# Five of seven layer-1 blocks in halves on TensorE, two pairs of buffers for them, and GpSimd's adds ordered behind VectorE's rests

### Which function is being tuned?

```python
e = stack([tbl_f[ids[:, f]] for f in range(40)], axis=1)      # (1024, 40, 16)
x = e
for k in (k0, k1, k2):                                        # (128,40,40), (128,128,40), (128,128,40)
    x = einsum('bhd,bmd,ohm->bod', x, e, k)
    outputs.append(sum(x, axis=-1))
h = concatenate([concatenate(outputs, axis=1), dense_ctx], axis=1)
h = maximum(h @ W_top1 + b_top1, 0); h = maximum(h @ W_top2 + b_top2, 0)
y = h @ W_top3                                                # (1024, 1)
```

### Which lines change?

Two more blocks, 0 and 5, go to TensorE in two parts. The parts have two buffers each instead of one (`room`). Each rounding and each rest stands ahead of a step of its own; those of block 0 are a group earlier than the others'. Five of GpSimd's adds of a group now wait for one of VectorE's rests. The sums that GpSimd and VectorE make have 2 buffers instead of 4. Two products and two blocks have moved by one or two steps, and the SBUF tensors are allocated in another order.

```diff
-ACCS = 4
+ACCS = 2
-PRODUCT_AT = [None, 1, 1, 11, 11, 21, 21]
-SPLIT = (2, 4, 6)
+PRODUCT_AT = [None, 3, 3, 11, 11, 21, 21]
+SPLIT = {0: (36, 39, 1), 2: (5, 9, 0), 4: (15, 19, 1), 5: (24, 27, 0), 6: (26, 29, 1)}
+ADD_BEHIND = {(0, 3): 2, (1, 3): 4, (2, 2): 5, (2, 3): 6, (3, 3): 0}
+HALVES = 2
+BLOCK_AT = [3, 8, 13, 18, 23, 30, 33]
-ROUND_AT = [5, 15, 25]
-REST_AT = [9, 19, 29]
-BLOCK_AT = [2, 8, 13, 18, 23, 28, 33]
...
-        prodH = sb("prodH", [PR, NG], f32r, align=LINE)
-        prodL = sb("prodL", [PR, NG], f32r, align=LINE)
+        prodH = sb("prodH", [PR, HALVES, NG], f32r, align=LINE)
+        prodL = sb("prodL", [PR, HALVES, NG], f32r, align=LINE)
...
+        def splits(S, j):
+            return len(SPLIT) * (S - EARLY) + list(SPLIT).index(j) + 1
+
+        def used_before(S, j):
+            same = [i for i in SPLIT if SPLIT[i][2] == SPLIT[j][2]]
+            k = same.index(j)
+            return BLOCKS * S + same[k - 1] + 1 - (0 if k else BLOCKS)
...
                     for i in range(1, ABANKS):
+                        if (c, i) in ADD_BEHIND:
+                            j = ADD_BEHIND[c, i]
+                            of = g + 1 if j else g + 2
+                            if (nxt if j else nxt2) and not is_early(T, of):
+                                To, go = group_at(T, of)
+                                pool.wait_ge(prod_rest, splits(To * GROUPS + go, j))
                         pool.wait_ge(act_done, ABANKS * K + i + 1)
...
-            def product_rest(T, g, k):
+            def product_rest(T, g, j):
...
-                dve.wait_ge(prod_high, len(SPLIT) * (S - EARLY) + k + 1)
-                dve.tensor_tensor(prodL[:, :], prod[:, SPLIT[k], :], prodH[:, :].bitcast(f32),
+                room = SPLIT[j][2]
+                dve.wait_ge(prod_high, splits(S, j))
+                dve.tensor_tensor(prodL[:, room, :], prod[:, j, :], prodH[:, room, :].bitcast(f32),
                                   ALU.subtract).then_inc(prod_rest, 1)
...
-            def round_product(T, g, k):
+            def round_product(T, g, j):
...
-                n = len(SPLIT) * (S - EARLY) + k
-                act.wait_ge(prod_ready, BLOCKS * S + SPLIT[k] + 1)
-                if due(n):
-
-                    act.wait_ge(prod_used, BLOCKS * (S if k else S - 1) + SPLIT[k - 1] + 1)
-                act.activation(prodH[:, :], prod[:, SPLIT[k], :], ACT.Copy).then_inc(prod_high, 1)
+                act.wait_ge(prod_ready, BLOCKS * S + j + 1)
+                act.wait_ge(prod_used, used_before(S, j))
+                act.activation(prodH[:, SPLIT[j][2], :], prod[:, j, :], ACT.Copy
+                               ).then_inc(prod_high, 1)
...
-                    pe.wait_ge(prod_rest, len(SPLIT) * (S - EARLY) + k + 1)
-                    pe.matmul(pX1[:, :], wS[:, k, 0, :], prodH[:, :], start=False, stop=False)
-                    pe.matmul(pX1[:, :], wS[:, k, 1, :], prodH[:, :], start=False, stop=False)
-                    pe.matmul(pX1[:, :], wS[:, k, 0, :], prodL[:, :], start=False,
+                    pe.wait_ge(prod_rest, splits(S, j))
+                    pe.matmul(pX1[:, :], wS[:, k, 0, :], prodH[:, room, :], start=j == 0, stop=False)
+                    pe.matmul(pX1[:, :], wS[:, k, 1, :], prodH[:, room, :], start=False, stop=False)
+                    pe.matmul(pX1[:, :], wS[:, k, 0, :], prodL[:, room, :], start=False,
                               stop=j == BLOCKS - 1).then_inc(prod_used, 1)
```

More of the change, by code:

```diff
@@ L104, in sem @@
             return ctx.enter_context(nc.semaphore(name))
[L106 to L109, removed]
         ident = sb("ident", [128, 128])
-        mask = sb("mask", [128, CHUNK_B])
         w0 = sb("w0", [PR, BLOCKS, H], align=LINE)
@@ L115, in build @@
         k2 = sb("k2", [H, M, H], align=LINE)
-        b1 = sb("b1", [128, 4])
-        b2 = sb("b2", [128, 2])
         w1 = sb("w1", [128, 3, 512])
         w2 = sb("w2", [128, 4, 256])
-        w3 = sb("w3", [128, 2])
         mixed = sb("mixed", [128, B])
@@ L133, in build @@
         wS = sb("wS", [PR, len(SPLIT), 2, H], f32r, align=LINE)
-        prodH = sb("prodH", [PR, NG], f32r, align=LINE)
-        prodL = sb("prodL", [PR, NG], f32r, align=LINE)
-        eT = sb("eT", [128, 2, CHUNKS, M])
+        prodH = sb("prodH", [PR, HALVES, NG], f32r, align=LINE)
+        prodL = sb("prodL", [PR, HALVES, NG], f32r, align=LINE)
         eRep = sb("eRep", [PR, 2, NG], align=LINE)
@@ L144, in build @@
         x2 = sb("x2", [128, 2, H], align=LINE)
-        eBlk = sb("eBlk", [128, CHUNKS, CHUNK_B, GM], align=LINE)
         G = sb("G", [H, 2, GM, TILE_B], align=LINE)
@@ L151, in build @@
         h2 = sb("h2", [128, 2, PIECE])
+        eBlk = sb("eBlk", [128, CHUNKS, CHUNK_B, GM], align=LINE)
+        eT = sb("eT", [128, 2, CHUNKS, M])
+        idx_all = sb("idx_all", [128, ALL_GROUPS * FIELDS], i32)
+        off = sb("off", [128, FIELDS], i32)
+        idx = sb("idx", [128, 2, FIELDS], i32)
+        rows = sb("rows", [128, 2, FIELDS, D])
+        mask = sb("mask", [128, CHUNK_B])
+        b1 = sb("b1", [128, 4])
+        b2 = sb("b2", [128, 2])
+        w3 = sb("w3", [128, 2])
         Gflat = G[:, :, :, :].rearrange("p a m b -> p (a m b)")
@@ L412, in fetch, with group @@
                     lambda q=q: gather(idx[:, g % 2, q:q + 1], g % 2, q) for q in range(FIELDS)]
-            def group(T, g, work, first):
+            def group(T, g, work, first, nxt, nxt2):
                 slots = CHUNKS * ADDS - first
@@ L442, in tile @@
                         n = FETCH_FIRST + sum(FETCHES[:g])
-                        group(T, g, ahead[n:n + FETCHES[g]], ADDS if g == 0 else 0)
+                        group(T, g, ahead[n:n + FETCHES[g]], ADDS if g == 0 else 0, True, True)
                     else:
-                        group(T, g, fetch(T, g + 3) if not last or g == 0 else [], 0)
+                        group(T, g, fetch(T, g + 3) if not last or g == 0 else [], 0,
+                              not last or g < GROUPS - 1, not last or g < GROUPS - 2)
             pool.wait_ge(idx_in, 32)
@@ L545, in group @@
                     if not is_early(T, g + 1):
-                        for k in range(len(SPLIT)):
-                            others.append((REST_AT[k], lambda k=k: product_rest(T, g + 1, k)))
+                        for j in SPLIT:
+                            if j:
+                                others.append((SPLIT[j][1], lambda j=j: product_rest(T, g + 1, j)))
                     others.append((X_LOW_LATE if late else X_LOW, lambda: x_low(T, g + 1)))
@@ L552, in group @@
                                    lambda: product(T, g + 2, 0)))
+                    if not is_early(T, g + 2):
+                        others.append((SPLIT[0][1], lambda: product_rest(T, g + 2, 0)))
                 in_steps(bank_work, others)
@@ L664, in activate, with group @@
                 a.then_inc(mlp_act, 1)
-            def group(T, g, nxt, zero, last):
+            def group(T, g, nxt, nxt2, zero, last):
                 def bank_work(s):
@@ L700, in group @@
                     if not is_early(T, g + 1):
-                        for k in range(len(SPLIT)):
-                            others.append((ROUND_AT[k], lambda k=k: round_product(T, g + 1, k)))
+                        for j in SPLIT:
+                            if j:
+                                others.append((SPLIT[j][0], lambda j=j: round_product(T, g + 1, j)))
+                if nxt2 and not is_early(T, g + 2):
+                    others.append((SPLIT[0][0], lambda: round_product(T, g + 2, 0)))
                 if last:
@@ L711, in tile @@
                 for g in range(GROUPS):
-                    group(T, g, not (last and g == GROUPS - 1), is_tile(T, 0), last)
+                    group(T, g, not (last and g == GROUPS - 1), not last or g < GROUPS - 2,
+                          is_tile(T, 0), last)
             copy_eT(0, 0)
@@ L750, in add_block @@
                 if j in SPLIT and not is_early(T, g):
-                    k = SPLIT.index(j)
+                    k, room = list(SPLIT).index(j), SPLIT[j][2]
                     if isinstance(T, int) and S == EARLY:
                         pe.wait_ge(wS_ready, 1)
-                    pe.wait_ge(prod_rest, len(SPLIT) * (S - EARLY) + k + 1)
-                    pe.matmul(pX1[:, :], wS[:, k, 0, :], prodH[:, :], start=False, stop=False)
-                    pe.matmul(pX1[:, :], wS[:, k, 1, :], prodH[:, :], start=False, stop=False)
-                    pe.matmul(pX1[:, :], wS[:, k, 0, :], prodL[:, :], start=False,
+                    pe.wait_ge(prod_rest, splits(S, j))
+                    pe.matmul(pX1[:, :], wS[:, k, 0, :], prodH[:, room, :], start=j == 0, stop=False)
+                    pe.matmul(pX1[:, :], wS[:, k, 1, :], prodH[:, room, :], start=False, stop=False)
+                    pe.matmul(pX1[:, :], wS[:, k, 0, :], prodL[:, room, :], start=False,
                               stop=j == BLOCKS - 1).then_inc(prod_used, 1)
```

### Where does the old version spend its time?

One profiled execution on the slowest core, in us unless ns is written; L12 is line 12 of the kernel. 1 busy time (PEld: TensorE's weight loads), 2 busy tenths in 40 slices (PEclk: granted clock), 3 DMA queues, 4 the chain that ended last, 5 costly groups with the idle time before them and its releaser, 6 DMA issues.

```text
span 1309.1 us, 25812 instructions
## 1 busy us (share of the span) xinstructions
PE 1269.3 (97%) x5632; PEld 991.0 (76%) x5632; DVE 1149.7 (88%) x3072; ACT 857.8 (66%) x2890; POOL 1026.0 (78%) x867
## 2 busy tenths in 40 slices
PE   1899999999999999999999999999999999999999
PEld 1577777777777777777777777777777777887787
DVE  3589899999999999999999999999999998787664
ACT  2466676676666767676776666766767766665562
POOL 7798888888888888888888888888888888653441
PEclk9899999999999999999999999999999999999999
DMA  6353222222222222222222222222222222220000
GB/s 180 94 189 80 68 69 72 64 65 58 63 48 67 72 68 62 64 62 47 61 69 71 64 63 57 55 54 68 72 64 64 57 64 47 65 55 17 3 3 1
DMA packets 136341, 84.07 MB, mean 64 GB/s; under 512 B 94176, under 2 KB 104672, under 8 KB 135969
## 3 DMA queue, kind: packets, MB, share of 16 engines
q1 hardware_dynamic: 125984, 80.28, 22.4%
q0 software_dynamic: 10240, 2.64, 2.7%
HBM read 76.31 MB, written 3.94 MB: 61 GB/s over the span
## 4 chain that ended last, share of the span: by engine, by line
PE 90%; DVE 4%; POOL 3%; issue 2%; ACT 0%; DMA 0%; SPq 0%; POOLq 0%; ACTq 0%
PE Y L876 21%; PE Y L878 21%; PE Y L877 21%; PE pX L760 8%; PE pG L772 5%; PE pP L784 5%; DVE acc L521 2%; POOL rows L397 2%; PE pX L755 1%; PE pX L756 1%; PE pX L757 1%; DVE prod L478 1%; PE pP L826 1%; PE pG L784 1%; PE pP L820 1%
## 5 line engine op out<-in xcount | busy, mean ns | idle before, releaser
L679 ACT ACTIVATE scaled<-Y,eT 128x128 f32<-128x128 f32 x2560 | 732.0, 371 | 399.4 <-PE Y L878 384.0
L521 DVE SCALAR_TENSOR_TENSOR acc<-Y,eT,acc 128x128 f32<-128x128 f32 x2560 | 698.7, 339 | 111.1 <-PE Y L878 95.5
L876 PE MATMUL Y<-k1H,xH 128*128 128x512 f32 x1280 | 596.2, 466 | 5.6 <-DVE acc L521 3.1
L429 POOL TENSOR_TENSOR acc<-acc,scaled 128x512 f32<-128x512 f32 x384 | 499.1, 1300 | 103.0 <-ACT scaled L679 93.9
L878 PE MATMUL Y<-k1H,xL 128*128 128x512 f32 x1280 | 502.8, 393 | 0.0
L877 PE MATMUL Y<-k1L,xH 128*128 128x512 f32 x1280 | 502.1, 392 | 0.0
L397 POOL DMA_INDIRECT rows<-in_table,idx x300 | 326.5, 1088 | 50.5 <-issue 26.1
L876 PEld LDWEIGHTS Y<-k1H,xH 128*128 128x128 f32 x1280 | 241.6, 189 | 84.7 <-DVE acc L521 22.8
L877 PEld LDWEIGHTS Y<-k1L,xH 128*128 128x128 f32 x1280 | 242.5, 189 | 72.5 <-issue 31.3
L878 PEld LDWEIGHTS Y<-k1H,xL 128*128 128x128 f32 x1280 | 240.6, 188 | 54.7
L425 POOL TENSOR_TENSOR acc<-scaled 128x512 f32<-128x512 f32 x128 | 169.4, 1324 | 96.8 <-ACT scaled L679 95.7
(11 more groups left out here) (81 smaller groups left out, 451.1 us busy)
## 6 DMA issues: line engine op xcount, KB each, us to landing
prod<-e SPq DMA_DIRECT2D x224, 240.0 KB
eRep<-e SPq DMA_DIRECT2D x32, 240.0 KB
rows<-in_table,idx POOLq DMA_INDIRECT x300
eBlk<-eT SPq DMA_DIRECT2D x256, 10.0 KB
e<-rows SPq DMA_DIRECT2D x192, 20.0 KB, 1.6
G<-in_k SPq DMA_DIRECT2D x1, 2560.0 KB, 12.3
mixed<-e SPq DMA_DIRECT2D x64, 40.0 KB
k<-in_k SPq DMA_DIRECT2D x1, 2560.0 KB, 10.6
```

Source lines behind the costliest of these rows:

```text
L429: pool.tensor_tensor(total, total, scaled[:, i, :], ALU.add).then_inc(add_done, 1)
L521: dve.scalar_tensor_tensor(total, Y[s % RING][:, q * H:(q + 1) * H], eT[:, g % 2, c, m:m + 1], total, ALU.mult, ALU.add).then_inc(stt_done, 1)
L679: o = act.activation(scaled[:, a, q * H:(q + 1) * H], Y[s % RING][:, q * H:(q + 1) * H], ACT.Copy, scale=eT[:, g % 2, c, m:m + 1])
L876: pe.matmul(y_, xH[:, half, x], k1H[:, w], start=True, stop=False)
```

### How fast was the old version?

| what | value |
|---|---|
| time, median of 3 runs | 1307.77 us (1307.11 to 1310.62) |
| profiled execution | 1311.0 us, span 1309.1 us, granted TensorE clock 0.997 |
| PE busy | 1269.3 us, 97% |
| DVE (VectorE) busy | 1149.7 us, 88% |
| POOL (GpSimd) busy | 1026.0 us, 78% |
| ACT (ScalarE) busy | 857.8 us, 66% |
| chain that ended last | PE 90%, DVE 4%, POOL 3%, issue 2% |

### What was predicted before the run?

The prediction took TensorE to bound the kernel: 1307.8 - 9.5 (halved blocks) + 1 (new short waits, longer weight split) = 1299.3 us, with 1296 to 1309 us in 8 of 10 cases.

### What happened to the run time?

Slower: a run takes 12.6% more time than it did.

The changed kernel took 1473.85 us (1470.26 to 1476.18, median of 5 runs) against 1309.33 us for the kernel before: a ratio of 1.1258, with a 95% interval of 1.1241 to 1.1275. It is slower by 164.5 us, where about 9 us of gain had been forecast. The profiled execution has a span of 1470.4 us.

What follows compares the result with a forecast made beforehand.

Steps and rivals of the forecast that it cites:

- TensorE bounds the kernel, so what shortens its stream counts: TensorE, busy 97% with 5.6 us of waiting before first matmuls, sets the time unless another engine starts to hold it.
- Two more halved blocks save 0.17 us each: On TensorE: a halved block takes 0.93 us against 1.10 for fp32; 56 x 0.17 = 9.5 us saved.
- Ordered rests get short: VectorE's rests, kept off GpSimd's adds, take 0.66 us, not 1.48; five a group cost 3.3 us, against 4.4 for three.
- GpSimd pays with late adds, but has 8 us free in a group: On GpSimd: five adds a group start up to 1.5 us later each, with about 8 us free of 40.
- 1 us for new short waits: Loss set against the gain: 1 us for new short waits and the longer split of weights at the start.
- The two sum buffers suffice: Two buffers are enough, since the sum of two chunks back is read about 1 us before GpSimd starts the next.
- The way to the other side: Late adds hold VectorE's first fold, then TensorE's banks, 0.6 us a group, 17 us: about 1315 us; chance of slower 0.12.

### Why was the prediction wrong?

The forecast was 1299.3 us, faster by some 9 us; measured were 1473.85 us, slower by 164.5 us. In short words: a product is VectorE's multiplication of a block, a rounding is ScalarE's copy of it in fp32r, a rest is what VectorE has left of the product behind the rounding; GpSimd's adds and VectorE's folds sum up the steps that TensorE has made.

The main cause of the loss is that VectorE's products, which read two tensors of SBUF, were pushed into the time of GpSimd's adds: a product went from 0.79 to 1.54 us, and with products replaced by a pass of the same size over one tensor (0.68 us), everything else of the change kept, the kernel took 1326.6 us. Two parts of the change did the pushing, GpSimd's waits for the rests and the move of two products from step 1 to step 3. With both taken out the kernel took 1311.3 us.

- **TensorE bounds the kernel, so what shortens its stream counts.** True of the kernel before (97% busy, 5.6 us of waiting), with the condition that no other engine starts to hold it. That condition failed: 128.0 us of TensorE's time went into waiting for folds of VectorE.
- **Two more halved blocks save 0.17 us each.** Right on TensorE's timeline: 1.09 us for an fp32 block against 0.93 us for a halved one, with the waits and the move taken out. The saving did not reach the time even then (1311.3 us).
- **Ordered rests get short.** Right in mechanism and close in size: 0.71 us against the 0.66 forecast, and five a group cost 99.0 / 28 = 3.5 us, against 3.3.
- **GpSimd pays with late adds, but has 8 us free in a group.** This is the step that failed. It counted GpSimd's free time and did not ask where the late adds would come to stand. The prediction had seen that a rest and an add do not run together, and a product is the same form of instruction as a rest, a two-input operation over 120 x 512. Most products had stood in gaps between GpSimd's adds; the late adds filled these gaps (92 of 224 products had an add beside them before, 151 in the changed kernel). With three such waits alone put on the kernel before, products went from 0.79 to 1.18 us and the kernel from 1308-1310 to 1344.7 us. Nor were the adds late by up to 1.5 us: they waited 273.7 us in 120 places, 2.3 us on average and up to 4.3. The sum allowed 1 us for new short waits; TensorE's waits for folds alone rose from 3.1 to 128.0 us.
- **The moved products were given no price.** On the kernel before the move alone cost 14 us (1322.7 us). Ahead of step 3 they stand beside GpSimd's first adds of the group and two steps nearer to ScalarE's rounding ahead of step 5, which then waits in ScalarE's order and holds up its scaling: ScalarE's roundings waited 29.5 us for products there, where they had sat idle 0.0 us.
- **The costs feed each other.** From the kernel with both taken out (1311.3 us), the move alone adds 50 us and the waits alone 76 us; together they add 163 us, 36 more than the sum. As the trace reads, a late product makes a late rounding, that a late rest, that a late add, and that the next late product; the waits close this loop. On the kernel before the waits cost 35 us and the move 14 us; no run puts both on it, so how much the two more halved blocks and waits and the fewer sum buffers add to the two costs stays open.
- **The two sum buffers suffice.** The trace bears it out: GpSimd was idle 40.6 us in all before its first adds of a chunk, of which 38.7 were put down to ScalarE's scaling; before it was 96.8 us.
- **The way to the other side** was named rightly as late adds, folds, TensorE's banks, but at 0.6 us a group. The wait for folds was 128.0 / 28 = 4.6 us a group, since the road through the products, the larger one, was left out. In the run with one-input products it was 18.1 / 28 = 0.65 us a group, and the loss about 17 us: the road that was named had about the size that was given to it.

The Trainium skill, on its page "SBUF — State Buffer", section "Who interferes with whom", says that a VectorE instruction with two SBUF inputs contends with a GpSimd instruction that reads SBUF, and that one with at most one SBUF input outside the two-port modes does not. The runs agree: 1.54 us for the two-input product and 0.68 us for the one-input pass in the same schedule. The folds, which read one tensor from PSUM and one from SBUF, stay at 0.34 us in every run. The section "SBUF: two separate sides" of the same page of the Trainium skill says that whichever of the two instructions starts first gets the ports that they share for the whole instruction. By the start times of the records, of which GpSimd's are rough, that does not come out here: in the changed kernel a product that began at 610.11, 0.61 us ahead of an add (610.72), took 3.67 us and ended 0.55 us behind the next add (611.96 to 613.23). What decides between the two is open.

### What carries over to other kernels?

When two engines cannot run some of their instructions side by side, list all such instructions of both, not the one that is to be helped: an order that frees one pair moves the other engine's work in time, and it may land on the next, as here on the products. Free time of an engine says that its work can be late, not that there is room where the late work falls. A wait that closes a loop between engines (here add, product, rounding, rest, add) can turn a delay into a lasting one, so look for such loops before adding it.

### What did the runs show of the hardware?

TensorE's clock fell in the changed kernel: its mean was 0.983 against 0.997 before, and it was 0.999 with the waits of the adds and the move of the products taken out. The windows of the changed kernel behind a wait of TensorE of 2.58 us (526.80) and behind one of 2.55 us (570.00 on; stretch, length, busy us of each engine with counts, granted clock, DMA share, GB/s), and then matmuls of the steps (start us, length us):

```profile
core 0: us, PE busy (x) PEld busy (x) DVE busy (x) ACT busy (x) POOL busy (x), PEclk, DMA share, GB/s
526.80:530.00 3.20, 3.20 (x12) 2.32 (x13) 3.20 (x13) 1.48 (x5) 1.37 (x2) 1.00 0.17 28
570.00:571.50 1.50, 1.00 (x2) 0.84 (x3) 1.50 (x7) 0.15 (x1) 1.34 (x2) 0.53 0.17 20
571.50:573.40 1.90, 1.90 (x6) 1.51 (x5) 1.01 (x4) 1.22 (x5) 0.55 (x1) 0.50 0.15 21
```

```profile
526.77 0.50 PE L900 MATMUL Y<-k1H,xH 128*128 128x512 f32 x1 [2.58 <-DVE acc L540]
...
570.50 0.80 PE L900 MATMUL Y<-k1H,xH 128*128 128x512 f32 x1 [2.55 <-DVE acc L540]
...
571.51 0.63 PE L902 MATMUL Y<-k1H,xL 128*128 128x512 f32 x1
571.94 0.63 PE L900 MATMUL Y<-k1H,xH 128*128 128x512 f32 x1
...
574.46 0.39 PE L901 MATMUL Y<-k1L,xH 128*128 128x512 f32 x1
574.68 0.39 PE L902 MATMUL Y<-k1H,xL 128*128 128x512 f32 x1
```

After the wait of 2.58 us that ended at 526.77 the clock stayed full; after the one of 2.55 us that ended at 570.50 it stood at about half, that is 1.2 instead of 2.4 GHz, for some 3 us. So a longer wait can leave the clock full, and the length of the wait alone does not tell. At half clock matmuls began 0.43 us apart (571.51, 571.94) where they begin 0.22 us apart at full clock (574.46, 574.68). Over the span the loss of clock is an estimate from the two means: 1470.4 x 0.017 = 25 us of full-speed time against 1309.1 x 0.003 = 4 before. So at most some 21 us of the 164.5 are waits of TensorE that came back a second time as a lower clock.
